# A decoder layer on eight cores: query and key parts written into their row blocks by the engines

## The diff under test

For the self attention `high` (ScalarE) and `low` (VectorE) write each 32-row block of the projection straight into the 32-partition block where its part belongs, and `third_copy` makes the third block. For the cross queries `rows_high`, `rows_low` and `third_copy` do it from the rotated parts. Cross keys still go through DRAM. The biases of q, k and v come from one-row matmuls (`bias_first`, and one in `project_v_raw`) that open the accumulation; the scale of the self queries moves into `s_heads`. The self values are placed by ScalarE instead of VectorE. Small inputs, biases and constant rows are loaded in other queues and other tiles, the parts of the small weights get other tiles, and the order of every engine's list is new: the cross key projections, the rotations and the weight splits come later or elsewhere. Many bank assignments change with it (`proj_bank`, `value_bank`, `cross_bank`, `ffn_banks`). The core of the diff:

```diff
+    def two_groups(r, part, i):
+        return r[quad(part), EC * i:EC * (i + 1)].rearrange("r g n -> r (g n)")
+    def third_copy(eng, unit, L, t, o):
+        eng.wait_ge(L.rhi if L is C else L.hi[o], QUADS * (t + 1))
+        to = rows(L, t, o)
+        out, high = to[quad(1 if o else 2)], to[quad(0)]
...
+    def max_banks(L, t):
+        return (psM[1], psX[0], psM[0]) if L is S and t == 0 else psM
...
@@ SyncE's order
+        sp.dma_start(rot[:, 2], a["ctx_T"]).then_inc(s_ctx, 16)
         load_late(0)
-        move_rows(S, 0, 0)
-        move_rows(S, 0, 1)
-        load_rows(S, 0, 0)
-        load_rows(S, 0, 1)
+        sp.dma_start(biases[:], a["biases"]).then_inc(s_const, 16)
+        sp.dma_start(stream[:]..., chunks(a["x_tok"], NT * NP)).then_inc(s_tok, 16)
         store_angles()
-        move_rows(S, 1, 0)
-        move_rows(S, 1, 1)
         load_angles()
-        load_rows(S, 1, 0)
-        load_rows(S, 1, 1)
         shift_row(S, 0)
-        sp.dma_start(stream[:]..., chunks(a["x_tok"], NT * NP)).then_inc(s_tok, 16)
         load_late(1)
-        move_rows(C, 0, 1)
-        shift_row(S, 1)
         load_ffn("wg")
-        load_rows(C, 0, 1)
-        move_rows(C, 1, 1)
+        shift_row(S, 1)
         load_ffn("wu")
+        move_rows(C, 0, 1)
+        load_ffn_down(0)
+        load_rows(C, 0, 1)
+        move_rows(C, 1, 1)
+        load_ffn_down(1)
         load_rows(C, 1, 1)
-        for i in range(2):
-            load_ffn_down(i)
-        for t in range(NT):
-            move_rows(C, t, 0)
-            load_rows(C, t, 0)
...
@@ ScalarE
-        def high(t, o):
+        def high(t, o, half):
-            for ch in range(EC):
-                nc.scalar.activation(part16[o][t][:, 0, ch], bank[:, bass.ts(ch, TOK)], ACT.Identity,
-                                     bias=bqk[:, o, ch:ch + 1]).then_inc(S.hi[o], 1)
+            for i in (2 * half, 2 * half + 1):
+                nc.scalar.activation(two_groups(rows(S, t, o), 0, i), bank[quad(i)], ACT.Copy).then_inc(S.hi[o], 1)
+        def rows_high(t):
+            act.wait_ge(C.hi[0], t + 1)
+            wait_spread(act, S, t)
+            for i in range(QUADS):
+                nc.scalar.activation(two_groups(rows(C, t, 0), 0, i),
+                                     part16[0][t][quad(i), 0].rearrange("r c n -> r (c n)"), ACT.Copy).then_inc(C.rhi, 1)
...
-        nc.scalar.activation(s_raw["wq"], s_raw["wq"], ACT.Copy, scale=S.d ** -0.5).then_inc(s_wq_scaled, 1)
...
+        nc.scalar.activation(first_act[:, 0:1], minus_half[:], ACT.Sin).then_inc(s_first, 1)
...
         nc.scalar.activation(angle[:, 2], angle[:, 2], ACT.Sin).then_inc(s_sines, 1)
+        nc.scalar.activation(first_act[:, 1:2], minus_half[:], ACT.Exp).then_inc(s_first, 1)
+        high(0, 0, 0)
...
+        place_v_self(1)
+        cw.split_high(act, "wq")
+        cw.split_high(act, "wo")
         probs(S, 0, 0)
         probs(S, 0, 1)
+        fw.split_high(act, "wg", 0)
         probs(S, 0, 2)
         probs(S, 0, 3)
         attn_high(S, 0, 0)
+        fw.split_high(act, "wg", 1)
+        plain(0)
...
@@ VectorE
+        def low(t, o, half):
+            bank, to = proj_bank(t, o), rows(S, t, o)
+            for i in (2 * half, 2 * half + 1):
+                dve.wait_ge(S.hi[o], QUADS * t + i + 1)
+                nc.vector.tensor_tensor(two_groups(to, 2 if o else 1, i), bank[quad(i)], two_groups(to, 0, i),
+                                        ALU.subtract).then_inc(S.lo[o], 1)
+        def rows_low(t):
+            for i in range(QUADS):
+                nc.vector.tensor_copy(two_groups(rows(C, t, 0), 1, i),
+                                      part16[0][t][quad(i), 1].rearrange("r c n -> r (c n)")).then_inc(C.rlo, 1)
...
@@ TensorE
+        def bias_first(t, o):
+            for ch in range(EC):
+                nc.tensor.matmul(proj_bank(t, o)[:, bass.ts(ch, TOK)], qkv_bias[0:1, o, bass.ts(ch, P)], ones[:],
+                                 start=ch == 0, stop=False, skip_group_check=True)
...
@@ TensorE's order behind the self scores of tile 0
+        project_out(S, 0, 0)
+        project(0, 1)
         transpose_maxima(S, 1)
+        transpose_attn(S, 0, 1)
+        project_v(0)
+        project(1, 1)
+        project_out(S, 0, 1)
+        project_v(1)
...
+        max_scores(C, 0, 0)
+        transpose_input(S, 1)
+        max_scores(C, 0, 1)
+        max_scores(C, 0, 2)
+        max_scores(C, 0, 3)
+        project(1, 0)
...
```

More of the change, by code:

```diff
@@ L54, with __init__ @@
 class Weights:
[L57 to L65, removed]
+    def __init__(self, nc, ctx, name, raw, loaded, hi={}, lo={}):
+        self.nc, self.raw, self.loaded = nc, raw, loaded
+        self.hi, self.lo = ({n: given[n] if n in given else ctx.enter_context(
+            nc.sbuf_tensor(f"{name}_{n}_{half}", list(w.shape), F32R))[:] for n, w in raw.items()}
+            for half, given in (("hi", hi), ("lo", lo)))
         self.pieces = {n: [slice(k, k + step) for step in (min(w.shape[1], max(1, 1024 // w.shape[2])),)
@@ L149, in __init__ @@
         if rope:
+            self.rhi = sem("q_rows_high")
+            self.rlo = sem("q_rows_low")
             self.xtr = sem("input_transposed")
@@ L312, in build, with rows, quad, wait_q_rows @@
     i_chunk = [slice(SEQ * b, SEQ * (b + 1)) for b in range(BPT)]
-    scratch = {L: a[f"{n}_scratch"] for L, n in ((S, "s"), (C, "x"))}
     x_out = out.rearrange("(t r p) e -> t p r e", r=NP, p=P)
     table = a["table"]
+    def rows(L, t, o):
+        return k3(L, t)[0:STACK] if o else Qr[t][:]
+    def quad(i):
+        return slice(i * ROWS, (i + 1) * ROWS)
+    def two_groups(r, part, i):
[4 more added lines that the diff above has]
+        out, high = to[quad(1 if o else 2)], to[quad(0)]
+        if unit is nc.scalar:
+            unit.activation(out, high, ACT.Copy).then_inc(L.third[o][t], 1)
+        else:
+            unit.tensor_copy(out, high).then_inc(L.third[o][t], 1)
+    def wait_q_rows(eng, L, t):
+        eng.wait_ge(L.rlo if L is C else L.lo[0], QUADS * (t + 1))
+        eng.wait_ge(L.third[0][t], 1)
     def wait_spread(eng, L, t):
@@ L497, in hidden_low @@
                                     h_parts[j][0].bitcast(F32), ALU.subtract).then_inc(f_hlo, 1)
-        pool.dma_start(biases[:], a["biases"]).then_inc(s_const, 16)
         nc.gpsimd.memset(minus_half[:], -0.5).then_inc(s_set, 1)
         pool.wait_ge(s_set, 1)
[L502 to L515, removed]
+        nc.gpsimd.memset(ones[:], 1.0).then_inc(s_ones, 1)
+        zero_values(S, 0)
+        zero_values(S, 1)
+        ctx_input(0)
+        ctx_input(1)
+        cw.split_low(pool, nc.gpsimd, "wv")
+        sw.split_low(pool, nc.gpsimd, "wo")
+        for done in (*S.qkproj, S.vproj):
+            pool.wait_ge(done, NT)
         waits_alone(pool)
@@ L701, in _ @@
-        input_high(f_xtr, f_xhi, 0)
-        for j in range(JOBS):
-            gate_tanh(0, j)
-            if j == 1:
-                attn_high(C, 1, 1)
-            hidden_high(0, j)
-        input_high(f_xtr, f_xhi, 1)
-        for j in range(JOBS):
-            gate_tanh(1, j)
-            hidden_high(1, j)
+        probs(C, 0, 2)
+        probs(C, 0, 3)
+        probs(C, 0, 4)
+        probs(C, 0, 5)
+        probs(C, 0, 6)
+        probs(C, 0, 7)
+        attn_high(C, 0, 0)
+        attn_high(C, 0, 1)
@@ new lines, in _ @@
+        probs(C, 1, 0)
+        probs(C, 1, 1)
+        probs(C, 1, 2)
+        probs(C, 1, 3)
+        probs(C, 1, 4)
+        input_high(C, 0)
+        attn_high(C, 1, 0)
+        probs(C, 1, 5)
+        probs(C, 1, 6)
+        probs(C, 1, 7)
+        gate_tanh(0, 0)
+        hidden_high(0, 0)
+        gate_tanh(0, 1)
+        attn_high(C, 1, 1)
+        hidden_high(0, 1)
+        gate_tanh(0, 2)
+        gate_tanh(0, 3)
+        hidden_high(0, 2)
+        input_high(C, 1)
+        hidden_high(0, 3)
@@ L902, in _ @@
-        nc.vector.tensor_copy(ident_bf[:], ident).then_inc(s_mask, 1)
-        angles()
-        low(1, 0)
-        dve.wait_ge(s_const, 16)
-        place_v(0)
-        spread_q(S, 0)
-        low(1, 1)
-        place_v(1)
-        for m in range(S.STEPS):
-            maxima(S, 0, m)
-        shifts(S, 0)
+        angles()
+        masks()
+        low(0, 0, 0)
+        low(0, 0, 1)
+        third_copy(dve, nc.vector, S, 0, 0)
+        low(0, 1, 0)
+        low(0, 1, 1)
+        third_copy(dve, nc.vector, S, 0, 1)
@@ new lines, in _ @@
+        spread_q(S, 0)
+        low(1, 0, 0)
+        maxima(S, 0, 0)
+        maxima(S, 0, 1)
+        maxima(S, 0, 2)
+        maxima(S, 0, 3)
+        shifts(S, 0)
+        low(1, 0, 1)
+        third_copy(dve, nc.vector, S, 1, 0)
+        low(1, 1, 0)
+        low(1, 1, 1)
+        spread_q(S, 1)
+        maxima(S, 1, 0)
+        normalise(S, 0, 0)
+        maxima(S, 1, 1)
+        attn_low(S, 0, 0)
+        normalise(S, 0, 1)
+        maxima(S, 1, 2)
+        maxima(S, 1, 3)
+        add_residual(S, 0, 0)
@@ L913, in _ @@
+        shifts(S, 1)
+        statistics(S, 0, 0)
```

(235 more changed lines are left out.)

542 lines of the change are left out of this document (242 added, 300 removed).

## The program it belongs to

```python
x = layernorm(x + attn(x))      # scores/4, causal mask, -slope*|i-j|, softmax, @ Wo.T + bo
x = layernorm(x + xattn(x, ctx, pos))
x = layernorm(x + ffn(x))

def attn(x):                    # q, k, v = x @ W.T + b, per head of 16
    scores = einsum('bhqd,bhkd->bhqk', q, k) / sqrt(16)
    scores = where(causal, -inf, scores) - slopes * abs(i - j)
    return einsum('bhqk,bhkd->bhqd', softmax(scores), v) @ Wo.T + bo

def xattn(x, ctx, pos):
    q = rope(x @ Wq, pos)       # heads of 8: pairs turned by pos * freqs
    k, v = split(ctx @ Wkv);  k = rope(k, pos)
    return softmax(q @ k.T / sqrt(8)) @ v @ Wout + bout

def ffn(x):
    return (silu(x @ w_gate.T) * (x @ w_up.T)) @ w_down.T
```

## The kernel as it stood

| | before |
|---|---|
| median of 2 runs (lowest to highest) | 171.27 us (170.76 to 171.78) |
| profiled execution, its own time | 171.29 us |
| its span on the slowest core (core 5) | 169.7 us |
| spans of the eight cores | 164.7 to 169.7 us |
| TensorE busy / weight loads | 114.2 / 97.7 us |
| VectorE, ScalarE, GpSimd busy | 91.1, 54.5, 51.8 us |
| granted TensorE clock, core 5 | 0.800 |
| the chain that ended last | PE 42%, DMA 25%, VectorE 11%, issue 10% |

### Its profile

The page is one execution under the profiler, slowest core; times in us unless marked ns, Lnnn a source line. Parts: engine busy times, 40 slices in busy tenths (PEclk is TensorE's granted clock), DMA queues, the critical chain, the costliest instruction groups (busy, mean ns, idle before and its releaser), DMA issues.

```text
span 169.7 us, 3572 instructions; the slowest of 8 cores (164.7 to 169.7 us)
## 1 busy us (share of the span) xinstructions
PE 114.2 (67%) x1188; PEld 97.7 (58%) x1188; DVE 91.1 (54%) x191; ACT 54.5 (32%) x90; POOL 51.8 (31%) x61
## 2 busy tenths in 40 slices
PE   0399917028977775326073179788899999999950
PEld 0278914015646564216061158677779999999950
DVE  0015898267456857646696165335455654366352
ACT  0414330017127526420850152234551524032400
POOL 5603420079400276240229400001010435125302
PEclk9999996555599999555555555769999999999996
DMA  4993555884109948112201300000000000001001
GB/s 137 177 293 99 157 126 161 190 197 147 44 10 248 307 111 277 53 33 65 56 8 58 97 0 4 0 8 0 4 2 6 0 0 0 4 0 35 31 0 64
DMA packets 6786, 13.61 MB, mean 80 GB/s; under 512 B 1300, under 2 KB 4244, under 8 KB 6500
## 3 DMA queue, kind: packets, MB, share of 16 engines
q1 hardware_dynamic: 6544, 12.82, 26.9%
q0 software_dynamic: 224, 0.56, 2.0%
HBM read 10.67 MB, written 2.65 MB: 79 GB/s over the span
## 4 chain that ended last, share of the span: by engine, by line
PE 42%; DMA 25%; DVE 11%; issue 10%; ACT 4%; POOL 2%; SPq 2%; DVEq 1%; POOLq 0%; ACTq 0%
PE pv L1146 5%; DMA cos_sin<-cos_sin_table 5%; DMA q<-in_f_wg 4%; DMA q_rows<-x_split_parts 4%; DMA x_split_parts<-q 4%; PE chain L1031 4%; PE max_scores L1100 3%; DMA s_split_parts<-k 3%; PE chain L1033 3%; PE chain L1032 3%; DVE q L769 3%; PE max_scores L1031 2%; PE scores L1032 2%; PE scores L1031 2%; PE max_scores L1033 2%
## 5 line engine op out<-in xcount | busy, mean ns | idle before, releaser
L490 POOL TENSOR_TENSOR rstd<-rstd,minus_half 128x1 f32<-128x1 f32 x12 | 6.7, 557 | 60.0 <-DVE rstd L832 58.1
L1146 PE MATMUL pv<-values,probs 128*64 128x64 f32 x384 | 19.3, 255 | 2.0 <-ACT probs L602 2.0
L602 ACT ACTIVATE probs<-scores 128x512 f32<-128x512 f32 x24 | 14.0, 595 | 18.7 <-PE scores L1128 18.4
L1146 PEld LDWEIGHTS pv<-values,probs 128*64 128x64 f32 x384 | 16.8, 165 | 4.2 <-issue 3.5
L777 DVE TENSOR_REDUCE maxima<-max_scores 128x8 f32<-128x512 f32 x18 | 11.8, 686 | 6.8 <-PE max_scores L1100 6.8
L496 POOL TENSOR_TENSOR self_w_then_hidden<-s_k,self_w_then_hidden 128x512 fp32r<-128x512 f32 x7 | 9.0, 1290 | 13.1 <-ACT self_w_then_hidden L641 13.1
L473 POOL TENSOR_TENSOR rot<-rot,cos_sin 128x512 f32<-128x512 f32 x4 | 5.6, 1392 | 20.0 <-DMA cos_sin<-cos_sin_table 12.5
L1128 PE MATMUL scores<-q,x_k 97*64 97x256 f16 x64 | 7.7, 332 | 4.7 <-DMA q<-maxima_t 4.7
L1100 PE MATMUL max_scores<-x_k,q 96*128 96x64 f16 x96 | 6.3, 241 | 6.5 <-DVE q L769 6.5
L1039 PE MATMUL chain<-q,probs 128*128 128x256 f32 x16 | 5.6, 515 | 7.1 <-ACT probs L645 7.1
L769 DVE TENSOR_SCALAR q<-q_rows,small_inputs 96x2048 f16<-96x2048 f16 x10 | 7.3, 779 | 5.6 <-DMA q_rows<-x_split_parts 5.0
(11 more groups left out here) (168 smaller groups left out, 352.5 us busy)
## 6 DMA issues: line engine op xcount, KB each, us to landing
probs<-in_late_w SPq DMA_DIRECT2D x2, 512.0 KB, 9.2
q<-in_f_wg SPq DMA_DIRECT2D x1, 1024.0 KB, 7.6
q<-in_f_wu SPq DMA_DIRECT2D x1, 1024.0 KB, 10.2
probs<-in_f_wd SPq DMA_DIRECT2D x2, 512.0 KB, 5.2
q<-in_x_T SPq DMA_DIRECT2D x2, 256.0 KB, 5.6
s_split_parts<-q SPq DMA_DIRECT2D x4, 128.0 KB
s_split_parts<-k SPq DMA_DIRECT2D x4, 128.0 KB
q_rows<-s_split_parts SPq DMA_DIRECT2D x2, 256.0 KB, 4.2
```

The source lines that it names most:

```text
L602: nc.scalar.activation(PT[pr][:, bass.ts(x, 512)], psX[k % 2][:], ACT.Exp).then_inc(L.exp, 1)
L1146: last = nc.tensor.matmul(psO[pr][(h % 2) * SEQ:(h % 2 + 1) * SEQ, col:col + VW], PT[pr][:, bass.ts(h, SEQ)], vb(L, t)[:, pr, h * L.VS:h * ...
```

## Measured

Run time went up by 1.7%.

The changed kernel takes 174.18 us (median of 11 runs, 172.06 to 175.80), the kernel before, timed beside it, 171.67 us. The ratio is 1.0168, with a 95% interval of 1.0094 to 1.0242: slower by 1.7%, where 157 us had been forecast. (Whether it is slower by more than 2% the interval leaves open.) The profiled execution took 173.58 us by the device, 172.0 us by the span of its slowest core, core 2.

A forecast was written before the change was run, and what follows sets the result against it. Transfers were taken to bound the kernel up to about 40 us and from 75 to 99 us, TensorE behind that. Minus 8.5, minus 4.5, minus 5 and plus 4 summed to minus 14: 157 us, range 148 to 167.

The forecast's parts named there:

- plus 4: Self stretch: cross key projections and k rotations now inside it, plus costlier one-row matmuls and narrow pieces, add 4 us.
- the "5" for the second cross tile: Second cross tile: removing its queries' way through DRAM saves 5 of the 9.8 us in which TensorE idles there.
- the estimated 0.5: Before the self attention: VectorE makes eight low pieces of 32x512 at about 0.5 us each.
- copies and spreads of at most 0.83 us each: Before the self attention: VectorE has four copies and spreads, each at most 0.83 us.
- the way to end slower: 174 us if late weight loads hold ScalarE's self exponentials until about 42 us and copies fill VectorE; slower by over 2%: 0.06.
- its two conditions: ScalarE holds each self exponential until about 42 us behind weight splits; narrow copies fill VectorE, so cross queries come no sooner.
- Minus 4.5: First cross tile: the queries' way from 75.02 to 82.60 us becomes small copies of about 3 us, saving 4.5 us.
- minus 8.5: Self stage: first self probabilities come at 31 us rather than 39.75, saving 8.5 us.

## Looking back

### Why the prediction was wrong

The main cause: the changed kernel did bring the self attention forward, by 10 us at the first exponential of the slowest core (8.1 us in the median of the cores), and two waits that its new order made took that back. VectorE's spreads of the second self tile (the spread writes each head's queries to columns of their own) met a row of GpSimd operations, and ScalarE met a weight load that had been issued too late. With both taken away, by one wait on GpSimd and by issuing one load ahead of the second self shift row instead of behind it, the changed kernel takes 162.54 us instead of 174.18, against 171.81 for the kernel before beside it; each alone gives 5.7 and 6.2 us. How the 10 us divide between the direct writing, the later rotations and the other changes of the order was not measured.

The step that failed: the sum carried the gain at the first exponential through to the end, with "plus 4" as the only term against it. From the first self exponential to the low part of the first cross queries (VectorE makes their low float16 half) the kernel before took 33.2 us (41.04 to 74.23) and the changed one 42.8 us (31.07 to 73.89), 9.6 us more; with both waits away it took 29.7 us, 3.5 us less. A second step failed in sign, the "5" for the second cross tile.

Point by point:

- That the kernel waited for transfers up to 40 us and for the queries' way through DRAM later was right: DMA falls from 25% to 4% of the chain that ended last.
- The first self exponential was forecast at 31 us instead of 39.75 for its table load. It came at 31.07, and the maxima were forecast near 20 us and came at 20.87. This step held on the core that was slowest, though each low piece of 32x512 took 0.7 us and not the estimated 0.5; over the eight cores the exponential came at 30.9 to 34.6 us.
- VectorE's "copies and spreads of at most 0.83 us each" held for the first self tile, where two spreads took 1.41 us. The sum has no price for what they meet behind it. Two spreads of the second self tile took 9.10 us (3.21 us for the first), while GpSimd ran the residual biases and four weight splits from 29.89 to 38.35 us, and TensorE idled 5.54 us. With GpSimd held back until the spreads were done they took 1.41 us, and the kernel 168.53 us. In the profiled execution the two cores whose spreads escaped have the shortest spans, 166.5 and 166.6 us against 172.0, and the time is that of the slowest core. The Trainium skill, page "SBUF — State Buffer", section "Who interferes with whom", says that VectorE in a two-port mode, as a `tensor_scalar` can enter, and GpSimd contend for one pair of ports and that whoever issues first has it while the other blocks. Seven of the eight cores agree with that rule: on two the spreads came ahead of GpSimd's additions and took 1.41 us, on five the first spread started 0.04 to 0.68 us behind the first addition and was held. On core 2, with 9.08 us, its record starts 0.07 us ahead of the addition, at the end of a DMA issue of GpSimd's, and it was held all the same.
- The forecast had no term for a new wait of ScalarE in the middle of the self stage. It named such waits, for loads issued behind the shift row, only as the way to end slower, with 174 us, and placed them at the first exponentials, which were not held. The one that came is at 50.06 us: the up weights are issued behind the second shift row, ScalarE waits 5.9 us for them ahead of the k rotation, and TensorE 5.3 us behind it. TensorE then also runs at a granted clock of 0.50 from 58 to 62 us, where it has 1.00 in the same work without the wait. With this load moved ahead of the shift row the kernel took 167.99 us. That the time came out at 174 as that sentence has it is luck in part: one of its two conditions was met, in another place, and the narrow copies did not have to fill VectorE for it.
- "Minus 4.5" for the first cross tile was too much. Low part to first maxima takes 11.2 us before and 10.5 us after (medians of the cores 11.2 and 10.3). Part of it is the same meeting with GpSimd, 4.17 us for three spreads instead of 2.07, and 1.5 us instead of 0.7 for the low part; but with GpSimd's splits of the down weights held back until these spreads were done, on top of the two edits, the stretch fell to 8.0 us and the time moved by 0.4 us only. Another 2.1 us is LayerNorm and residual work that stands in VectorE's order between the copies and the spreads (77.67 to 79.78 us). With the queries sent through DRAM again in the new order this stretch took 13.5 us in the median of four cores against 9.3, so the copies are worth 4.3 us there, close to the term; what the term missed is that the new order lengthens the way itself.
- "I count 5" for the second cross tile was wrong in sign. From the first to the second tile's maxima it takes 13.8 us before (85.44 to 99.28) and 21.4 us after (84.37 to 105.80). The direct way itself saves: in this order DRAM costs 5.6 us more in that stretch, though by a wait of ScalarE that the order of before would not have. But the new order puts the second tile's projection behind four groups of maxima scores and its rotation behind all eight, and then the first probabilities ahead of the second tile's maxima. Some comes back behind it: from these maxima to the end 70.4 us before and 66.2 us after. This part is read from the traces; an order with the second rotation earlier was not tried.
- With both waits away the kernel reaches 162.54 us, 5.5 us above the forecast of 157. Against the kernel before its trace has 7.8 us less up to the first exponential, 3.5 less up to the low part, 0.8 less in the first cross tile, 7.4 more up to the second tile's maxima and 4.3 less behind them, 9.0 less in all. The self stage is thus 6.8 us better than the terms for it, minus 8.5 and plus 4, and the two cross tiles are 3.7 and 8.1 us worse than theirs.

### What to carry to other kernels

When an order moves work, look at what each moved operation will stand beside, on other engines too: a VectorE copy or scalar operation priced at 0.8 us in a quiet stretch can last as long as GpSimd's run of tensor operations beside it, 5.95 us here. For every load issued from an in-order list, write down which waits stand in front of it there, and which engine stands in its own order for its data; a 1 MB load that could be issued 23 us sooner (at 27.20 instead of 50.63 us) cost 6 us here. And look at the span of each core: a difference between cores of one execution that goes with one instruction's duration is a hint that costs nothing, and one edit then tests it.

### What the runs showed of the hardware

- VectorE's operation waits not just for the GpSimd instruction in flight. On core 2 the first spread (3.21 us, 0.75 us of work) lasted until both residual biases were done, and the second (to 38.90) for the rest of one split and three full ones behind it. Only between them was there a change of turn: the split at 32.34 us took 1.27 us, and 0.73 us on core 5. A gap in GpSimd's row lets the spread through: on core 3 GpSimd stood idle for 0.76 us behind the third split, and the second spread ended there, after 3.67 us instead of 5.95. The Trainium skill, page "SBUF — State Buffer", same section, has the pair of ports held "for the whole instruction"; this run shows it lost for several in a row.
- An operation with both inputs in SBUF is held as well: the low part of the cross queries (128x512) took 1.49 us beside GpSimd's split of the down weights and 0.68 us without it.
- Who comes first is not fixed: in one execution of one program two cores of eight escaped the meeting, with GpSimd's start 3.2 us later on core 5 than on core 2. The metric is the slowest core, so it shows the meeting even where some cores escape.
- TensorE's granted clock: behind the 5.3 us in which TensorE stood idle it was 0.50 (58 to 62 us), and 1.00 in the same work of the same core without that wait. A wait can so cost more than its own length: the gain here was 6.2 us.
- A one-row f32 matmul is no cheaper than a full one: the eight bias matmuls of the first tile (1x256) start 0.43 us apart, and so do the full 128-row projections right behind them. The bias matmuls stand on the chain from 2.93 to 6.67 us, and the projections follow at once; in the kernel before they began at 7.11 us.
